# A third of the up projection kept from the second pass to the third, x parked in DRAM, and integer steps moved from VectorE to GpSimd

**Trace summary.** How to read it: one execution, slowest core, us unless ns; L and a number is a source line. 1 busy time by engine, 2 the same in 40 slices (tenths; PEclk the granted TensorE clock), 3 DMA queues, 4 the chain that set the end, 5 groups by cost and what they waited for, 6 DMA issues and landing times. The chain is left out here.

```text
span 2171.9 us, 28827 instructions
## 1 busy us (share of the span) xinstructions
PE 1849.6 (85%) x8960; PEld 1074.1 (49%) x8960; DVE 1602.3 (74%) x4000; ACT 1068.0 (49%) x2736; POOL 629.0 (29%) x960
## 2 busy tenths in 40 slices
PE   6899999999998799999989989798997200699997
PEld 4344444544435466666644434575454100367675
DVE  3877767868853478888754988665887699699995
ACT  2366666666673455555524977342333300254443
POOL 5123123132111012111100640243223003377775
PEclk9899999999999899999999999999999555799999
DMA  7526144154010700000000000003001100000000
GB/s 181 95 49 99 31 70 82 27 89 85 12 60 20 230 1 1 1 1 1 1 1 0 0 1 0 20 0 95 0 18 34 21 0 22 15 15 16 15 16 20
DMA packets 57182, 78.54 MB, mean 36 GB/s; under 512 B 21460, under 2 KB 46411, under 8 KB 53323
## 3 DMA queue, kind: packets, MB, share of 16 engines
q1 hardware_dynamic: 54719, 76.36, 16.3%
q10 hardware_dynamic: 2316, 0.40, 0.1%
HBM read 49.28 MB, written 27.06 MB: 35 GB/s over the span
## 5 line engine op out<-in xcount | busy, mean ns | idle before, releaser
L551 DVE TENSOR_REDUCE nm<-banks 128x1 f32<-128x512 f32 (+3 forms) x608 | 369.1, 656 | 128.8 <-PE banks L747 102.9
L493 ACT ACTIVATE PT<-banks 128x512 f32<-128x512 f32 (+3 forms) x768 | 345.3, 493 | 190.2 <-PE banks L760 177.0
L760 PE MATMUL banks<-Qs,XT 99*128 99x512 bf16 (+3 forms) x768 | 249.3, 331 | 10.4 <-ACT PT L493 10.1
L1780 PE MATMUL banks<-XT,wguT 128*128 128x512 f32 x576 | 250.6, 597 | 8.2 <-ACT room L1772 5.1
L743 PE MATMUL banks<-XT,Qs 96*128 96x512 bf16 (+3 forms) x768 | 235.1, 337 | 21.2 <-DVE nm L551 11.5
L1231 ACT ACTIVATE Pr<-banks,nmx 128x77 f32<-128x77 f32 x512 | 158.9, 329 | 86.6 <-DVE nmx L1103 86.6
L426 POOL TENSOR_SCALAR_AFFINE_SELECT PT<-PT 128x512 f32<-128x512 f32 x128 | 81.2, 635 | 376.0 <-ACT PT L493 375.9
L1780 PEld LDWEIGHTS banks<-XT,wguT 128*128 128x128 f32 x576 | 110.1, 192 | 146.4 <-issue 130.7
L775 PE MATMUL banks<-PT,V 128*32 128x512 f32 (+3 forms) x1536 | 163.6, 498 | 0.0
L2632 PE MATMUL banks<-wguT,h_xqT 128*128 128x352 f32 x512 | 159.2, 464 | 0.1
L760 PEld LDWEIGHTS banks<-Qs,XT 99*128 99x128 bf16 x768 | 73.6, 98 | 172.8 <-ACT PT L493 121.8
(11 more groups left out here) (353 smaller groups left out, 3740.4 us busy)
## 6 DMA issues: line engine op xcount, KB each, us to landing
parts_d<-part SPq DMA_DIRECT2D x96, 128.0 KB, 2.4
Qs<-parts_d SPq DMA_DIRECT2D x96, 128.0 KB, 4.9
XT<-parts_d SPq DMA_DIRECT2D x16, 384.0 KB, 9.4
vw_d<-room SPq DMA_DIRECT2D x32, 154.0 KB
VW<-vw_d SPq DMA_DIRECT2D x12, 384.0 KB
X<-in_x_dram SPq DMA_DIRECT2D x4, 1024.0 KB, 11.0
XT<-parts_d SPq DMA_DIRECT2D x16, 256.0 KB, 6.1
out_dram<-vt_xo SPq DMA_DIRECT2D x32, 128.0 KB, 1.7
```

What stands on the lines that cost most here:

```text
L493: act.activation(PT[:, K % 3, h, 0:n], scores_at(G, k, h)[:, 0:n], ACT.Exp, scale=HD0 ** -0.5).then_inc(exp_done, 1)
L551: dve.tensor_reduce(out, a, AX.X, ALU.max, negate=True).then_inc(s_maxed, 1)
L760: mm = pe.matmul(o[:, 0:q1 - q0], Ks[0:ROWSM, G % NG, h, j * P:(j + 1) * P], Qs[0:ROWSM, G % NG, h, q0:q1], start=True, stop=True)
L1780: mm = pe.matmul(ps[:, m, :], env.wguT[:, c, k, m * P:(m + 1) * P], env.XT[:, c, BLK * b:BLK * b + BLK], start=c == 0, stop=c == CH - 1)
```

**Timings so far.**

| what | before |
|---|---|
| device time, median of 3 (lowest to highest) | 2175.31 us (2172.12 to 2180.18) |
| the profiled execution: its time, its span | 2173.58 us, 2171.9 us |
| busy over the span: PE, DVE, ACT, POOL | 85%, 74%, 49%, 29% |
| 1200 to 1260 us (second pass): PE, DVE, ACT, POOL busy | 60.00, 58.99, 53.64, 40.44 us; granted clock 1.00 |
| 1297 to 1357 us (third pass): PE, DVE, ACT, POOL busy | 60.00, 51.27, 45.41, 0.00 us; granted clock 1.00 |
| 48 matmuls of line 1780 in a row, second pass | 20.76 us |
| mean of one: reduction of up in PSUM (L1688), product (L1733), maximum of a product unit (L1673) | 677, 3463, 1739 ns |
| mean of one: rounding of up by ACT (L1772), of the product by ACT (L1762), maximum over 1024 (L1726) | 773, 1234, 1210 ns |
| VectorE copy of 128x512 from PSUM in another stage (L1119) | 0.69 us |
| GpSimd copy of 128x256 (L1423), tensor_scalar of 128x8 (L406) | 396, 253 ns |
| scales of the third pass ready (L1709 ends), last maximum of it ends (L1726) | 1284.4 us, 1369.0 us |

**Task.**

```python
def act_qdq(x):
    qmax = 2.0 ** (ACT_BITS - 1) - 1.0
    scale = jnp.maximum(jnp.max(jnp.abs(x)) / qmax, 1e-12)
    return jnp.clip(jnp.round(x / scale), -qmax - 1.0, qmax) * scale
...
x = act_qdq(x)
up = act_qdq(x @ lpbq_dequant(w_up).T)
gate = act_qdq(x @ lpbq_dequant(w_gate).T)
sig = fixed_qdq_u16(jax.nn.sigmoid(gate))
gate = act_qdq(gate * sig)
o = act_qdq(gate * up)
return o @ lpbq_dequant(w_down).T
...
x = _layernorm(x + _L0_ffn_ref(x, L0_ffn_w_gate, L0_ffn_w_up, L0_ffn_w_down), axis=-1)
```

**Change tried.**

- SyncE writes X (the 4 MB of x that the last stage adds) to DRAM in four DMAs at the start of the first pass. When a block of the third pass has been read out of X's place, SyncE loads that block of x back; VectorE waits for all of it before the last stage's additions.
- In the second pass VectorE copies groups 2 and 5 of each block of up (of six) from PSUM into X's place, beside taking their maximum. The third pass projects only the other four groups.
- GpSimd rounds the kept groups in the third pass, from X's place into the buffer of up.
- The subtraction that ends a rounding moves to GpSimd for the odd units of the second pass (1536 elements in each partition) and for blocks 1 to 7 of the third pass, there in three pieces of 1024 elements and not in one of 3072. Block 0 stays on VectorE, in three pieces too.

```diff
--- before.py
+++ after.py
@@ -1617,6 +1617,12 @@
          u_done, u_maxed, g_scaled, g_int, sig, sig_scaled, sig_int, prod, h_maxed,
          us_reduced, us_turned, us_chain, us_widened, us_spread, us_scales,
          v_done, v_int, h_step, h_int, hu, hu_maxed) = (sem(n) for n in names)
+        x_out, up_kept, w_int, h_first, g_odd = (sem(n) for n in ("x_out", "up_kept", "w_int", "h_first", "g_odd"))
+        x_in = [sem(f"x_in{b}") for b in range(NBLK)]
+        KEPT, FRESH = (2, 5), (0, 1, 3, 4)
+        TILES = NT // NBLK
+        x_d = nc.dram_tensor("x_d", [P, NT, D], F32, kind="Internal").ap()
+        up_at = lambda b, k: env.X[:, TILES * b + 2 * k:TILES * b + 2 * k + 2, :].rearrange("p a c -> p (a c)")
         UNIT, UNITS, PAIRS = BLK // 2, 2 * NBLK, M0 // 2
         small = sb("f0_small", [P, 8])
         most_g, all_g, inv_g, spare = (small[:, k:k + 1] for k in range(4))
@@ -1633,6 +1639,14 @@
             buffer = env.room[:, 0:M0 * BLK]
             SG = buffer.rearrange("p (u m n) -> p u m n", u=2, m=M0)
             U = buffer.rearrange("p (m n) -> p m n", m=M0)
+
+            @block.sync
+            def _(sp):
+                for k in range(4):
+                    sp.dma_start(x_d[:, NT // 4 * k:NT // 4 * k + NT // 4, :], env.X[:, NT // 4 * k:NT // 4 * k + NT // 4, :]).then_inc(x_out, 16)
+                for b in range(NBLK):
+                    sp.wait_ge(w_int, len(KEPT) * b + len(KEPT))
+                    sp.dma_start(env.X[:, TILES * b:TILES * b + TILES, :], x_d[:, TILES * b:TILES * b + TILES, :]).then_inc(x_in[b], 16)
 
             @block.vector
             def _(dve):
@@ -1665,6 +1679,8 @@
                 step.then(dve.tensor_scalar(unit_us[:, 1:2], s_g, 2.0 ** -16, None, ALU.mult))
 
                 def sig_to_int(j):
+                    if j % 2 == 1:
+                        return
                     dve.wait_ge(g_scaled, j + 1)
                     dve.tensor_scalar(unit_of(j), unit_of(j), MAGIC, None, ALU.subtract).then_inc(g_int, 1)
 
@@ -1686,6 +1702,10 @@
                         m = M0 // 2 * (j % 2) + i
                         dve.wait_ge(u_done, M0 // 2 * j + i + 1)
                         dve.tensor_reduce(most_u[:, j // 2, m:m + 1], ps[:, m, :], AX.X, ALU.max, apply_absolute_value=True).then_inc(u_maxed, 1)
+                        if m in KEPT:
+                            if j == 0:
+                                dve.wait_ge(x_out, 64)
+                            dve.tensor_copy(up_at(j // 2, KEPT.index(m)), ps[:, m, :]).then_inc(up_kept, 1)
                     if j > 1:
                         largest(j - 2)
                 limit(UNITS - 1)
@@ -1708,19 +1728,21 @@
                 step.then(dve.reciprocal(inv_us, s_us))
                 dve.tensor_tensor(f_us, inv_us, unit_us, ALU.mult).then_inc(us_scales, 1)
 
-                def prod_to_int(b):
-                    dve.wait_ge(h_step, PAIRS * (b + 1))
-                    dve.tensor_scalar(block_of(b), block_of(b), MAGIC, None, ALU.subtract).then_inc(h_int, 1)
-
-                prod_to_int(0)
+                for i in range(PAIRS):
+                    dve.wait_ge(h_step, i + 1)
+                    Hi = block_of(0)[:, 2 * i:2 * i + 2, :]
+                    dve.tensor_scalar(Hi, Hi, MAGIC, None, ALU.subtract).then_inc(h_first, 1)
                 for b in range(NBLK):
-                    dve.wait_ge(h_int, b + 1)
                     for i in range(PAIRS):
-                        dve.wait_ge(v_int, M0 * b + 2 * i + 2)
+                        if b == 0:
+                            dve.wait_ge(h_first, i + 1)
+                        else:
+                            dve.wait_ge(h_int, PAIRS * (b - 1) + i + 1)
+                        dve.wait_ge(v_int, len(FRESH) * b + (2, 3, 4)[i])
+                        if i > 0:
+                            dve.wait_ge(w_int, len(KEPT) * b + i)
                         Hi = block_of(b)[:, 2 * i:2 * i + 2, :]
                         dve.scalar_tensor_tensor(out=Hi, in0=U[:, 2 * i:2 * i + 2, :], scalar=-MAGIC, in1=Hi, op0=ALU.add, op1=ALU.mult).then_inc(hu, 1)
-                    if b + 1 < NBLK:
-                        prod_to_int(b + 1)
                     for i in range(PAIRS):
                         dve.wait_ge(hu, PAIRS * b + i + 1)
                         dve.tensor_reduce(most_h[:, b, i:i + 1], block_of(b)[:, 2 * i:2 * i + 2, :], AX.XY, ALU.max,
@@ -1728,9 +1750,28 @@
 
             @block.gpsimd
             def _(pool):
+                def sig_to_int(j):
+                    pool.wait_ge(g_scaled, j + 1)
+                    pool.tensor_scalar(unit_of(j), unit_of(j), MAGIC, None, ALU.subtract).then_inc(g_odd, 1)
+
                 for j in range(UNITS):
+                    if j % 2 == 0:
+                        sig_to_int(j + 1)
                     pool.wait_ge(sig_int, j + 1)
                     pool.tensor_tensor(unit_of(j), unit_of(j), SG[:, j % 2, :, :], ALU.mult).then_inc(prod, 1)
+
+                pool.wait_ge(us_scales, 1)
+                for b in range(NBLK):
+                    for k, m in enumerate(KEPT):
+                        pool.wait_ge(up_kept, len(KEPT) * b + k + 1)
+                        if b > 0:
+                            pool.wait_ge(hu, PAIRS * (b - 1) + m // 2 + 1)
+                        pool.tensor_scalar(U[:, m, :], up_at(b, k), f_u, MAGIC, ALU.mult, ALU.add).then_inc(w_int, 1)
+                    if b + 1 < NBLK:
+                        for i in range(PAIRS):
+                            pool.wait_ge(h_step, PAIRS * (b + 1) + i + 1)
+                            Hi = block_of(b + 1)[:, 2 * i:2 * i + 2, :]
+                            pool.tensor_scalar(Hi, Hi, MAGIC, None, ALU.subtract).then_inc(h_int, 1)
 
             @block.scalar
             def _(act):
@@ -1748,7 +1789,7 @@
                 for j in range(UNITS):
                     if j + 1 < UNITS:
                         scale(j + 1)
-                    act.wait_ge(g_int, j + 1)
+                    act.wait_ge((g_int, g_odd)[j % 2], j // 2 + 1)
                     if j > 1:
 
                         act.wait_ge(prod, j - 1)
@@ -1766,18 +1807,20 @@
                     rise(0, i)
                 for b in range(NBLK):
                     for m in range(M0):
-                        act.wait_ge(v_done, M0 * b + m + 1)
-                        if m % 2 == 0 and b > 0:
-                            act.wait_ge(hu, PAIRS * (b - 1) + m // 2 + 1)
-                        act.activation(U[:, m, :], ps[:, m, :], ACT.Identity, scale=f_u, bias=magic[:]).then_inc(v_int, 1)
+                        if m in FRESH:
+                            q = len(FRESH) * b + FRESH.index(m)
+                            act.wait_ge(v_done, q + 1)
+                            if b > 0:
+                                act.wait_ge(hu, PAIRS * (b - 1) + m // 2 + 1)
+                            act.activation(U[:, m, :], ps[:, q % M0, :], ACT.Identity, scale=f_u, bias=magic[:]).then_inc(v_int, 1)
                         if m % 2 == 1 and b + 1 < NBLK:
                             rise(b + 1, m // 2)
 
             @block.tensor
             def _(pe):
-                def project(b, m, k, done):
+                def project(b, m, k, done, bank=None):
                     for c in range(CH):
-                        mm = pe.matmul(ps[:, m, :], env.wguT[:, c, k, m * P:(m + 1) * P], env.XT[:, c, BLK * b:BLK * b + BLK],
+                        mm = pe.matmul(ps[:, m if bank is None else bank, :], env.wguT[:, c, k, m * P:(m + 1) * P], env.XT[:, c, BLK * b:BLK * b + BLK],
                                        start=c == 0, stop=c == CH - 1)
                     mm.then_inc(done, 1)
 
@@ -1799,17 +1842,20 @@
                     for m in range(M0):
                         if b > 0:
                             pe.wait_ge(u_maxed, M0 * (b - 1) + m + 1)
+                            if m in KEPT:
+                                pe.wait_ge(up_kept, len(KEPT) * (b - 1) + KEPT.index(m) + 1)
                         else:
                             pe.wait_ge(g_kept, M0 * (NBLK - 1) + m + 1)
                         project(b, m, 1, u_done)
-                for b in range(NBLK):
-                    for m in range(M0):
-                        if b > 0:
-                            pe.wait_ge(v_int, M0 * (b - 1) + m + 1)
-                        else:
-                            pe.wait_ge(u_maxed, M0 * (NBLK - 1) + m + 1)
-                        project(b, m, 1, v_done)
-                    if b == 0:
+                for q in range(len(FRESH) * NBLK):
+                    if q >= M0:
+                        pe.wait_ge(v_int, q - M0 + 1)
+                    else:
+                        pe.wait_ge(u_maxed, M0 * (NBLK - 1) + q + 1)
+                        if q in KEPT:
+                            pe.wait_ge(up_kept, len(KEPT) * (NBLK - 1) + KEPT.index(q) + 1)
+                    project(q // len(FRESH), FRESH[q % len(FRESH)], 1, v_done, q % M0)
```

(3 more changed lines are left out.)

**Estimate beforehand.** The prediction had TensorE level with a VectorE and GpSimd chain in the second pass, and TensorE binding the third before the change; 2175 + 12 (second pass) - 7 (third pass) gave 2180 us, range 2161 to 2193.

**After the run.** The kernel now needs 1.3% more time.

The kernel after takes 2204.22 us, the median of 4 executions (2197.91 to 2205.86), beside 2174.26 us before (4 executions): a ratio of 1.0132, with a 95% interval of 1.0114 to 1.0149. The change makes the kernel 30 us slower.

The account below looks back on a forecast made before the run.

Parts of the forecast that it names:

- The size of the step: Second pass: GpSimd's integer step on 1536 elements estimated at 1.5 to 2.1 us, from 0.555 us for 256.
- The second pass: VectorE waits about 1.4 us for GpSimd's step; two units grow from 10.4 to about 12.2 us, seven times: +12 us.
- The exclusion itself: Both passes: GpSimd and VectorE exclude each other for in-place integer steps and for VectorE operations with two SBUF inputs.
- The third pass: Blocks fall from 10.3 to about 9.5 us, multiplies and GpSimd's five operations excluding each other: -7 us.
- a pass shorter by 20 us: Third pass, if multiplies don't exclude GpSimd: blocks take 7.0 us, second pass grows only 5 us, time 2160 us.
- The kept third and x in DRAM: Two copies cost 1.2 us per two units; third-pass blocks' sixteen matmuls take 6.9 us; 4 MB out and last reload hide.
- The way named to a slower time: Whole kernel: if handovers cost more and TensorE's clock falls in its new gaps, the time is 2192 us.

**Why the prediction was wrong: GpSimd's integer step cost 4.1 us and not 1.5 to 2.1 us.**

The kernel became 30 us slower, from 2174 to 2204 us, mainly because the change gave GpSimd 29 integer steps in a form that is slow there: a TENSOR_SCALAR with a single subtraction, 4.1 us for 1536 elements in each partition and 2.8 to 3.8 us for 1024. Writing the same 29 steps as a multiplication by 1.0 and an addition of the negative constant (the fast form, below), with nothing else touched, brought the 8 of 1536 elements to 1.47 us and the 21 of 1024 to 1.04 us (medians), and the kernel to 2158.8 us, 0.6% below the kernel before (ratio 0.9938, interval 0.992 to 0.9957).

- **The size of the step, wrong.** The prediction took 1.5 to 2.1 us for 1536 elements, scaled from a TENSOR_SCALAR of the kernel before that took 0.555 us for 256. That one multiplies and adds. The profile names both alike, since its rows don't show the arithmetic. The subtraction took 4.1 us for 1536 and 2.76 us for 1024 where nothing held it up. This is the term that failed, and both passes hang on it. A row of the kernel before could have warned, the comparison of line 2468:

```profile
L2468 POOL TENSOR_SCALAR room<-d_rows 128x1080 bf16<-128x1080 f32 x3 | 11.7, 3892 | 109.3 <-DVE d_rows L2533 109.3
```

  It takes 3.6 ns for an element, with two comparisons. It also writes bf16, in reversed order, so it gives no price for the subtraction, but it shows how far rows of this name can differ. The prediction did not draw on it.

- **The second pass, right in mechanism, wrong in size.** The prediction said that GpSimd and VectorE exclude each other for such in-place operations, so that VectorE would wait for GpSimd's step, and put two units at 12.2 us after 10.4, +12 us in all. They took 14.19 us, and the pass grew by 26.2 us (94.1 to 120.3). The sum of the prediction works with the measured step: 0.9 us saved, 1.2 us for two copies, and a wait of 3.5 us (4.45 less 0.96) and not 1.4 make +3.8 us for two units, seven times 27 us. With the fast form the wait was 0.9 us and the pass 101.9 us; with all integer steps on VectorE again it was 101.8 us, so that even in the fast form the move gained nothing in this pass, and the copies alone made it 7.7 us longer. With the step in the slowest form tried, subtraction and addition, at 5.4 us, it was 130.1 us.

- **The exclusion itself, right.** Behind a GpSimd step of 4.10 us, VectorE's step was recorded with 4.45 us and ended 0.82 us after it. The page "SBUF — State Buffer" of the Trainium skill, in "Who interferes with whom", says that an operation of VectorE in its two-port mode and one of GpSimd shut each other out for the whole instruction, and that two SBUF inputs contend with GpSimd's reads. The trace agrees in both directions: beside the multiplies of the third pass, which read two tiles of SBUF, GpSimd's subtraction grew from 2.76 to 3.72 us, and a multiply from 1.21 to as much as 2.05 us.

- **The third pass, wrong in its sign.** The prediction had a block fall from 10.3 to about 9.5 us, with 4.9 to 6.2 us of GpSimd's work in it, and the pass give back 7 us. GpSimd's work was 11.5 us: three subtractions in 10.21 us and two roundings in 1.36 us. A block took 11.5 us, and the pass grew by 6.6 us (83.6 to 90.2). So GpSimd bound the pass by itself; the gain of TensorE, which had 16 matmuls for a block and not 24, could not be seen. With the fast form the pass fell to 65.0 us, 18.6 us below before, although the exclusion stayed. The prediction had put GpSimd's five operations of a block at 5.6 us; in the fast form they take 4.5 us (three of 1.04 and 1.36 for the two roundings), so even there its block of 9.5 us was too long: blocks took 6.8 to 8.5 us, where 3.5 us of multiplies and 4.5 us of GpSimd's work one after the other would be 8.0. It also tied a pass shorter by 20 us, and a time of 2160 us, to multiplies that don't exclude GpSimd; with the fast form the pass was 18.6 us shorter, and the kernel took 2158.8 us, although they do.

- **The kept third and x in DRAM, right.** The prediction put the two copies of each two units at 1.2 us, the 16 matmuls left to a block at 6.9 us and VectorE's multiplies and reductions at as much, and the transfers at nothing. With all steps on VectorE again and the rest of the change in place the kernel took 2165.6 us (ratio 0.9952, interval 0.9935 to 0.997): the sixteen copies cost 7.7 us in the second pass, the saved matmuls gave 12.2 us in the third, where VectorE with 8.46 us a block took over from TensorE with 10.3. The 4 MB written were hidden, as forecast: the first pass took 87.7 us after and 87.6 before. The last reload was issued 17 us before the first addition that reads it, and each reload landed within 3.7 us.

- **The way named to a slower time.** The prediction had 2192 us as its slow case, by handovers and TensorE's clock. The time lies beyond that, mainly by the size of the step. TensorE's granted clock did fall in its new gaps, to 0.89 in 1300 to 1360 us of the kernel after and 0.66 in 1360 to 1400. It did not set the pace of the third pass: from one block's first multiply to the next one's it was 11.53 us five times in a row, through both stretches, with GpSimd busy. Whether the lower clock (0.96 in 1200 to 1280 us) costs anything in the second pass was not tried.

**What to carry to other kernels.**

Price a GpSimd TENSOR_SCALAR only from a row whose source line has the same arithmetic, or measure it: here x - c is written faster as x * 1.0 + (-c), 1.47 and not 4.1 us for 1536 elements. When work moves from VectorE to GpSimd, count it on both engines while VectorE's in-place and two-input operations run beside it. A change that has several parts should be timed with each form of its moved instructions before the whole is thrown away: this one was a loss of 1.3% in one spelling and a gain of 0.6% in another. And each moved part deserves a time of its own: with the fast form the steps moved in the second pass gained nothing (101.9 against 101.8 us with them on VectorE), those moved in the third gained 6.4 us.

**What the runs showed of the hardware.**

GpSimd's TENSOR_SCALAR on f32 in SBUF, in place, shortest times where nothing held it up:

| operations | elements in each partition | time |
|---|---|---|
| multiply, add | 1536 / 1024 | 1.46 / 1.04 us |
| add, multiply | 1536 | 1.46 us |
| subtract | 1536 / 1024 | 4.07 / 2.76 us |
| add | 1024 | 2.76 us |
| multiply, subtract | 1024 | 3.62 us |
| subtract, add | 1536 | 5.38 us |

From the two sizes, an element costs 0.8 ns in the fast pair ((1.46 - 1.04) us over 512) and 2.6 ns with a single operation ((4.07 - 2.76) us over 512). Why a single addition is slower than an addition with a multiplication by one was not settled; the runs show only that it is.

The page "GPSIMD Engine Reference" of the Trainium skill, in "Engine selection", calls operations with one input roughly line-rate on GpSimd. The two pairs of addition and multiplication come nearest to that, with 1.46 us for 1536 elements beside VectorE's 0.96 us for the same step as a subtraction; the subtraction on GpSimd, with 4.07 us, does not, and here the measurement decides.
